# The first expert layer's chosen rows, normalised in their 64 slots and handed to the attention by a product

### What does this kernel compute?

```python
def _L0_ffn_ref(x, W_r, b_r, W1, b1, W2, b2, ...):      # K = 64 rows of each batch
    weights = x @ W_r + b_r
    topk_vals, topk_idx = jax.lax.top_k(weights, K)
    threshold = topk_vals[:, -1]
    sel_mask = weights > threshold
    xg = take(x, topk_idx)
    h = gelu(xg @ W1 + b1)
    blk = h @ W2 + b2
    gate = topk_vals > threshold
    vals = blk * (wg * gate)
    processed = zeros.at[topk_idx].add(vals)
    return processed + x * (~sel_mask)
x = L0_attn_a_x                                     # (4, 1024, 256)
x = x + _L0_attn_a_ref(_layernorm(x), ...)
x = x + _L0_ffn_ref(_layernorm(x), ...)             # expert layer a
x = x + _L0_attn_b_ref(_layernorm(x), ...)          # causal softmax attention
x = x + _L0_ffn_ref(_layernorm(x), ...)             # expert layer b
```

### Which lines change?

The expert rows are no longer added to `x` before the attention. `x` itself is gathered, with its mean and reciprocal deviation, and the gathered rows are normalised in the slots. `x` gets only the unchosen rows' `xn`, half by half. The four tiles of a half are normalised with a reciprocal deviation that is zero for chosen rows, and transposed by products with the identity; the chosen rows' new values are formed, normalised and split in their 64 slots, and one product with `scatT` adds them to the transposed tile. The values of the expert network join `x` through products in the banks of O. The fold of a query weight is split in two.

```diff
+            pass_on(0)
+            dve.wait_ge(rows_and_xgT_ready, 1)
+            nc.vector.tensor_scalar(xn_rows[:, :], xg_rows[:, 0:D], xg_rows[:, MEAN:MEAN + 1], xg_rows[:, RSTD:RSTD + 1],
+                                    ALU.subtract, ALU.mult).then_inc(slot_step, 1)
+            beside.moments_of(dve, 0)
+            beside.fold(dve, 0)
+            dve.wait_ge(other_ready, 1)
+            nc.vector.tensor_tensor(other_rows[mine, :], other_rows[mine, :], xg_rows[mine, 0:D], ALU.add).then_inc(slot_step, 1)
+            for n in range(2):
+                take_hidden(dve, n)
+            beside.normalise(dve, 0, range(ST))
+
+            dve.wait_ge(weights_taken, 1)
+            dve.wait_ge(blk_ready, 1)
+            dve.wait_ge(slot_step, 2)
+            nc.vector.scalar_tensor_tensor(new_rows[mine, :], ps_blk[mine, :], xg_weight[mine, 0:1], other_rows[mine, :],
+                                           ALU.mult, ALU.add).then_inc(slot_step, 1)
+            dve.wait_ge(other_ready, 2)
+            dve.wait_ge(slot_step, 3)
+            nc.vector.tensor_tensor(new_rows[mine, :], new_rows[mine, :], out_rows[mine, :], ALU.add).then_inc(slot_step, 1)
+            dve.wait_ge(slot_step, 4)
+            nc.vector.bn_stats(slot_stats[mine, :], new_rows[mine, :]).then_inc(slot_step, 1)
+            dve.wait_ge(slot_step, 5)
+            nc.vector.bn_aggr(slot_moments[mine, :], slot_stats[mine, :]).then_inc(slot_step, 1)
+            dve.wait_ge(slot_step, 6)
+            nc.vector.tensor_scalar(slot_var[mine, :], slot_moments[mine, 1:2], EPS, None, ALU.add).then_inc(slot_step, 1)
+            for dst in (value_rows[mine, :], vals_hi[mine, :]):
+                nc.vector.scalar_tensor_tensor(dst, ps_blk[mine, :], xg_weight[mine, 0:1], out_rows[mine, :], ALU.mult, ALU.add)\
+                    .then_inc(slot_step, 1)
+            dve.wait_ge(slot_root, 1)
+            for dst in (normed_rows[mine, :], vals_lo[mine, :]):
+                nc.vector.tensor_scalar(dst, new_rows[mine, :], slot_moments[mine, 0:1], slot_rstd[mine, 0:1], ALU.subtract, ALU.mult)\
+                    .then_inc(slot_step, 1)
+            dve.wait_ge(slot_step, 11)
+            nc.vector.tensor_tensor(vals_lo[other, :], normed_rows[mine, :], vals_lo[mine, :].bitcast(F32), ALU.subtract)\
+                .then_inc(beside.slots_normed, 1)
+            beside.fold(dve, 1)
+            nc.vector.tensor_tensor(vals_hi[other, :], value_rows[mine, :], vals_hi[mine, :].bitcast(F32), ALU.subtract)\
+                .then_inc(beside.values_ready, 1)
+            pass_on(1)
+            beside.moments_of(dve, 1)
...
-                    last = nc.tensor.matmul(ps_rows[rows, :], onehot[:, t + i, :], m.xn[:, t + i, :], start=t == 0, stop=t == T - 2)
-            last.then_inc(gathered, 1)
+                    src = m.xn[:, t + i, :] if beside is None else x[:, t + i, 0:WIDE]
+                    last = nc.tensor.matmul(ps_rows[rows, :], onehot[:, t + i, :], src, start=t == 0, stop=t == T - 2)
+                last.then_inc(gathered, 1)
...
     def root(self, pool, f, passed):
+
         pool.wait_ge(self.var_ready, f + 1)
         self.nc.gpsimd.tensor_tensor(self.rstd[:, f, :], self.var_eps[:, f, :], self.m.minus_half[:, 0:ST], ALU.pow)\
             .then_inc(self.rstd_ready, 1)
+        pool.wait_ge(self.rstd_ready, f + 1)
+        self.nc.gpsimd.tensor_tensor(self.rstd_left[:, f, :], self.rstd[:, f, :], passed[:, f * ST:(f + 1) * ST], ALU.mult)\
+            .then_inc(self.masked_ready, 1)
...
+            def turn(f, k, dst):
+
+                for i in range(ST):
+                    if k == 0:
+                        pe.wait_ge(w.xn_ready, f * ST + i + 1)
+                    nc.tensor.matmul(dst[:, i * P:(i + 1) * P], xn[:, f * ST + i, k * P:(k + 1) * P], ident[:, :], start=i == 0, stop=False)
+
+            def turn_slots(f, k, dst):
+
+                pe.wait_ge(w.scat_ready, f + 1)
+                pe.wait_ge(w.slots_normed, 1)
+                return nc.tensor.matmul(dst[:, :], places.vals_lo[:, k * P:(k + 1) * P], places.scatT[:, half_rows(f)], start=False, stop=True)
+
+            def scatter(dst, n, t):
+
+                nc.tensor.matmul(dst[:, n * D:(n + 1) * D], places.scatT[:, t * P:(t + 1) * P], places.vals_hi[:, :], start=n == 0, stop=False)
...
                 if kind == "X":
-                    for i in range(ST):
-                        if b == 0:
-                            pe.wait_ge(xn_ready, a * ST + i + 1)
-                        last = nc.tensor.transpose(dst[:, i * P:(i + 1) * P], xn[:, a * ST + i, b * P:(b + 1) * P], ident[:, :])
+                    if a:
+                        turn(a, b, dst)
+                    last = turn_slots(a, b, dst)
...
                 if kind == "O":
+                    if a == 0:
+                        pe.wait_ge(w.values_ready, 1)
+                        for n in range(2):
+                            scatter(dst, n, b + 2 * n)
...
+                    t = ST + i + 2 * n
+                    scatter(dst, n, t)
+                    nc.tensor.matmul(dst[:, n * D:(n + 1) * D], ident[:, :], x_sb[:, t, 0:D], start=False, stop=False)
...
+            for k in range(DK):
+                turn(0, k, ps_f[k])
+            pe.wait_ge(w.scat_ready, 1)
+            for _ in range(WARM_SLOTS):
+                nc.tensor.matmul(ps_b[0][:, 0:P], ones_b[:, :], ones_b[:, :], start=True, stop=True)
```

More of the change, by code:

```diff
@@ L1221, in layer1_inputs @@
             "wo": wo.reshape(D, HKV, GROUP, DH).transpose(1, 3, 2, 0).reshape(HKV, P, GROUP * D)}
-WARM_BACK, WARM_ADDS = 6, 58
+WARM_BACK, WARM_SLOTS = 6, 20
 class Places:
@@ L1240, in __init__ @@
         self.onehot = sb("onehot", [P, T, CAPACITY])
-        self.xg_rows = sb("xg_rows", [P, D])
+        self.xg_rows = sb("xg_rows", [P, XW])
         self.xgT = sb("xgT", [P, DK, CAPACITY])
@@ L1269, in select_ffn @@
         banks = [ctx.enter_context(nc.psum_tensor(f"bank{i}_{tag}", [P, 512], F32)) for i in range(8)]
-        ps_h, ps_hT, ps_out, ps_scat, ps_rows = banks[0:2], banks[2:4], banks[0:4], banks[4:6], banks[5][:, 0:D]
+        ps_h, ps_hT, ps_out, ps_scat = banks[0:2], banks[2:4], banks[0:4], banks[4:6]
+        WIDE = D if beside is None else RSTD + 1
+        ps_rows = banks[5][:, 0:WIDE]
         ps_pos, ps_weight = banks[6][:, 0:T], banks[6][:, 128:129]
@@ L1274, in select_ffn @@
         GROUPS = [slice(i * CAPACITY, (i + 1) * CAPACITY) for i in range(2)]
+        ps_blks = [ps_blk, ps_blk if beside is None else banks[2][:, 256:256 + CO]]
         PART = DFF // 4
@@ L1294, in select_ffn @@
         blk_ready = sem("blk_ready")
-        vals_high = sem("vals_high")
-        vals_ready = sem("vals_ready")
         passed_on = sem("passed_on")
-        out_ready = sem("out_ready")
-        added = sem("added")
-        stored = sem("stored")
+        if beside is None:
+            vals_high = sem("vals_high")
+            vals_ready = sem("vals_ready")
+            out_ready = sem("out_ready")
+            added = sem("added")
+            stored = sem("stored")
+        else:
+            xn_rows, other_rows, out_rows = (sb(name, [P, D]) for name in ("xn_rows", "other_rows", "out_rows"))
+            new_rows, normed_rows, value_rows = (sb(name, [P, D]) for name in ("new_rows", "normed_rows", "value_rows"))
+            slot_stats, slot_moments = sb("slot_stats", [P, 6]), sb("slot_moments", [P, 2])
+            slot_var, slot_rstd = sb("slot_var", [P, 1]), sb("slot_rstd", [P, 1])
+            slot_step = sem("slot_step")
+            slot_root = sem("slot_root")
+            other_ready = sem("other_ready")
+            beside.scat_ready = scat_ready
         def store(queue, i):
@@ L1318, in _, with take_hidden, pass_on_and_normalise, pass_on @@
                 sp.wait_ge(stored, ADDS * 16)
+        def take_hidden(dve, n):
+            dve.wait_ge(h_turned, n + 1)
+            nc.vector.tensor_copy(hT[:, n, :], ps_hT[n][:, 0:PART]).then_inc(hT_ready, 1)
+        def pass_on_and_normalise(dve):
+            mine, other = GROUPS
+            def pass_on(f):
+                for t in range(f * T // 2, (f + 1) * T // 2):
+                    dve.wait_ge(gathered, t // 2 + 1)
+                    last = nc.vector.scalar_tensor_tensor(x[:, t, 0:D], m.xn[:, t, 0:D], passed[:, t:t + 1], x[:, t, 0:D], ALU.mult, ALU.add)
+                last.then_inc(passed_on, 1)
+                dve.wait_ge(passed_on, f + 1)
+            pass_on(0)
[38 more added lines that the diff above has]
+            beside.moments_of(dve, 1)
@@ L1340, in _ @@
             dve.wait_ge(router.normed, len(router.arrivals))
+            if beside is not None:
+                pass_on_and_normalise(dve)
+                return
             for t in range(T):
@@ L1344, in _ @@
             last.then_inc(passed_on, 1)
-            if beside is not None:
-                beside.fold(dve)
             for n in range(2):
-                dve.wait_ge(h_turned, n + 1)
```

(90 more changed lines are left out.)

### Where does the old version spend its time?

One profiled execution on the slowest core, in us unless ns is written; L12 is line 12 of the kernel. 1 busy time (PEld: TensorE's weight loads), 2 busy tenths in 40 slices (PEclk: granted clock), 3 DMA queues, 4 the chain that ended last, 5 costly groups with the idle time before them and its releaser, 6 DMA issues.

```text
span 375.1 us, 6448 instructions; the slowest of 8 cores (371.0 to 375.1 us)
## 1 busy us (share of the span) xinstructions
PE 360.5 (96%) x2142; PEld 274.0 (73%) x2142; DVE 270.5 (72%) x653; ACT 224.4 (60%) x490; POOL 210.2 (56%) x216
## 2 busy tenths in 40 slices
PE   8999999999999999999999999999999999999996
PEld 7876877777778777877768767767665877766655
DVE  4696876687687677696678788876867667883663
ACT  1797766466655466657376664555155787894453
POOL 4368476457655456576556866574254759770520
PEclk9989999998999999999999999999999999999999
DMA  7990102007201001000000000036000000000001
GB/s 170 238 293 24 57 3 70 2 0 220 67 8 64 0 2 56 1 3 0 2 0 0 3 2 0 3 99 209 2 0 3 0 3 0 0 2 0 1 2 56
DMA packets 9381, 15.57 MB, mean 42 GB/s; under 512 B 2563, under 2 KB 6276, under 8 KB 9222
## 3 DMA queue, kind: packets, MB, share of 16 engines
q1 hardware_dynamic: 8806, 14.92, 13.6%
q10 hardware_dynamic: 544, 0.26, 0.2%
HBM read 14.65 MB, written 0.52 MB: 40 GB/s over the span
## 4 chain that ended last, share of the span: by engine, by line
PE 77%; DVE 8%; ACT 7%; issue 3%; DMA 3%; SPq 1%; POOL 0%; DVEq 0%; ACTq 0%; POOLq 0%
PE proj L1004 15%; PE ps_w L1115 12%; PE ps_o L1076 7%; PE ps_s L1055 7%; PE ps_o L1070 7%; PE ps_u L1089 5%; PE ps_y_c L2133 4%; DMA raw_v<-in_wv 3%; PE ps_b_c L2110 2%; PE ps_f_c L2041 2%; PE ps_f_c L2062 2%; DVE qT L592 1%; ACT probs_hi_c L1973 1%; PE ps_o L1123 1%; ACT probs_c L1971 1%
## 5 line engine op out<-in xcount | busy, mean ns | idle before, releaser
L920 POOL TENSOR_TENSOR swapped<-swapped,sin_sb 128x512 f32<-128x512 f32 x40 | 53.1, 1334 | 39.2 <-ACT swapped L796 39.1
L944 POOL TENSOR_TENSOR v_dec_lo<-v_dec,v_dec_hi 128x512 fp32r<-128x512 f32 x28 | 36.3, 1296 | 38.3 <-ACT v_dec_hi L831 38.1
L1004 PE MATMUL proj<-xnT_hi,wkq_hi 128*128 128x512 f32 x74 | 43.6, 589 | 0.1
L934 POOL TENSOR_TENSOR q_dec<-qT,outer_sb 128x512 f32<-128x512 f32 x28 | 41.0, 1465 | 4.1 <-DVE qT L592 2.5
L795 ACT ACTIVATE swapped<-proj 64x512 f32<-64x512 f32 x37 | 22.0, 595 | 27.4 <-PE proj L1004 27.3
L1924 POOL TENSOR_TENSOR probs_lo_c<-probs_c,probs_hi_c 128x512 fp32r<-128x512 f32 (+3 forms) x34 | 33.0, 996 | 9.5 <-ACT probs_hi_c L1973 9.3
L840 ACT ACTIVATE oT_hi<-ps_o 128x512 fp32r<-128x512 f32 x28 | 16.6, 594 | 33.0 <-PE ps_o L1076 33.0
L820 ACT ACTIVATE v_dec<-v_rows,vdecay_sb 128x128 f32<-128x128 f32 x112 | 35.6, 390 | 0.3
L592 DVE TENSOR_TENSOR qT<-qT,swapped 128x512 f32<-128x512 f32 x32 | 32.9, 1046 | 1.5 <-POOL swapped L920 1.4
L1055 PE MATMUL ps_s<-qT,kT 128*128 128x512 f32 x64 | 33.7, 608 | 0.1
L634 DVE TENSOR_TENSOR oT_lo<-ps_o,oT_hi 128x512 fp32r<-128x512 f32 x28 | 19.3, 689 | 19.7 <-ACT oT_hi L840 19.7
(11 more groups left out here) (337 smaller groups left out, 962.7 us busy)
## 6 DMA issues: line engine op xcount, KB each, us to landing
raw_wo<-in_wo SPq DMA_DIRECT2D x4, 512.0 KB, 3.5
w<-in_w SPq DMA_DIRECT2D x2, 1024.0 KB
raw_kq<-in_wkq SPq DMA_DIRECT2D x3, 640.0 KB, 4.0
x_sb<-in_x SPq DMA_DIRECT2D x4, 256.0 KB, 5.9
rope_c<-in_a_rope SPq DMA_DIRECT2D x1, 1024.0 KB, 7.6
decay_sb<-in_decay SPq DMA_DIRECT2D x1, 768.0 KB, 10.9
outer_sb<-in_outer SPq DMA_DIRECT2D x1, 768.0 KB, 11.4
sel_in_c<-in_a_sel SPq DMA_DIRECT2D x1, 768.0 KB, 7.0
```

Of the source, the lines that this page charges most:

```text
L920: nc.gpsimd.tensor_tensor(swapped[:, r % NSWAP, :], swapped[:, r % NSWAP, :], sin[:, f * HALF:(f + 1) * HALF], ALU.mult)\
L934: nc.gpsimd.tensor_tensor(q_dec[:, s % 2, :, :], qT[:, f, :, i * P:(i + 1) * P], outer[:, g * GROUP:(g + 1) * GROUP, :], ALU.mult).then_in ...
L944: nc.gpsimd.tensor_tensor(v_dec_lo[:, n % 2, :], v_dec[:, n % 2, :], v_dec_hi[:, n % 2, :].bitcast(F32), ALU.subtract)\
L1004: last = nc.tensor.matmul(dst, lhs(k, a), rhs(k, b), start=i == 0, stop=i == len(PRODUCTS) - 1)
```

### How long did it take before?

| | |
|---|---|
| median of three runs | 374.08 us (373.76 to 374.16) |
| profiled execution, time | 376.79 us |
| profiled execution, span of the slowest core | 375.1 us (cores 371.0 to 375.1) |
| PE busy | 360.5 us, 96% of the span |
| VectorE busy | 270.5 us, 72% |
| ScalarE busy | 224.4 us, 60% |
| GpSimd busy | 210.2 us, 56% |
| chain that ended last | PE 77%, VectorE 8%, ScalarE 7%, issue 3%, DMA 3% |

### Faster or slower?

Run time went up by 1.7%.

The changed kernel takes 380.07 us (380.02 to 380.41, four runs), beside 373.92 us for the kernel before: ratio 1.0166, 95% interval 1.0148 to 1.0184, or 6.15 us more. The profiled execution has a span of 378.6 us (cores 376.0 to 378.6). PE is busy for 358.9 us (95%), VectorE for 274.7, ScalarE for 224.8, GpSimd for 211.0. VectorE's share of the chain that ended last rose from 8% to 12%.

The account below looks back on a forecast made before the run. The prediction took VectorE, through half 1's chain at the hand-over from the first expert layer to the attention, to bind. 374.1 + 0.3 (that chain) + 0.4 (eight more PE products) = 374.8 us, range 372.8 to 376.4.

Parts of the forecast that it names:

- The expert product comes 0.3 us later: Hand-over from first expert layer to attention: one more VectorE step before the expert product makes it 0.3 us later.
- P starts near 264.2, some 3 us earlier: First projection after the expert product: half 0's chain gets shorter, so P starts near 264.2 instead of 267.36.
- Half 1's chain in VectorE's queue binds, and P's gain is lost in the wait for it: Hand-over to the attention: half 1's normalising in VectorE's queue doesn't get shorter, so P finishes early and waits.
- Plus 0.3 us there: End of half 1's chain, its last tiles turned: near 272.1 against 271.8 before, so plus 0.3 us.
- A wait of P costs only its length: Between P and half 1's turning: P finishes early and waits; the sum has no further term for this wait.
- Eight more products later, 0.4 us: Later on PE: eight more products of 256 columns, about 1 us, half in a tail with filler; 0.4 us added.

### Why was the prediction wrong?

The forecast was 374.8 us, within 372.8 to 376.4; measured were 380.07. The main cause is one VectorE operation, the tensor_scalar that normalises the gathered rows, put between their eviction and the product that transposes them. It started while GpSimd zeroed the tile `vals` with one instruction of 3.51 us, waited for its end, and took 3.02 us. TensorE stood still for 3.16 us, and its clock fell to 1.2 GHz for the first expert product. Put alone into the kernel before, as a plain copy of the gathered rows, that operation cost 5.60 us. Written in the changed kernel in a form that doesn't wait, it gave back only 2.9, because two smaller losses then came up in the new structure; they are told below.

Half 0 and half 1 are the first and the second four tiles, P the first projection of the attention, and the first K product the first one that lays out the keys. A tile is turned when it is transposed.

- *The expert product comes 0.3 us later.* This step failed: it came 6.0 us later on the slowest core, 4.7 to 6.2 over all cores. The step priced the new operation as one short VectorE step, without asking what GpSimd did beside it; the trace before shows the fill with 3.0 us left at the end of the rows' eviction (251.04 to 254.55 us, and 251.54). Written as a scalar_tensor_tensor the operation took 0.48 us under the same fill; with the fill cut into eight the tensor_scalar itself took 0.50. So of the 6.0 us some 2.5 are the wait. About 2.9 are the clock: with TensorE's gap filled and the stall kept, the product came 2.9 us earlier. The remaining 0.6 is the operation at its own length, with its hand-overs.
- The Trainium skill, "SBUF — State Buffer", section "Who interferes with whom", tells of this wait: VectorE and GpSimd have a pair of SBUF ports in common, tensor_scalar can take it in its two-port modes, whoever comes first holds it for the whole instruction, and a VectorE operation with two SBUF inputs isn't held up by a GpSimd instruction that only writes. The traces agree as far as they show it: 3.02 us behind one long fill, 0.50 beside short ones, 0.48 for the form with two inputs.
- *P starts near 264.2, some 3 us earlier.* From the end of the expert product to P took 9.5 us before and 5.7 after, so 3.8 us were gained there, and less the 0.6 of the new operation that is what was forecast. Against the 6.0 us of delay P still came 2.2 us later. With the stall taken away it came 2.0 us earlier than before: the path from the expert product to P took 6.8 us there, as VectorE reached the new rows later (see the wait in a second place below).
- *Half 1's chain in VectorE's queue binds, and P's gain is lost in the wait for it.* This held. From the expert product to the first K product took 16.2 us before and 16.0 after, though the path to P had got 3.8 us shorter. With the stall gone, moving 1.2 us of folding out of half 1's way left P's start where it was and brought half 1's last turn forward by 1.3 us. The time fell by 2.2 us, the clock behind the shorter wait included.
- *Plus 0.3 us there.* With the stall gone half 1's last turn was 1.1 us later than before, not 0.3: half 0's four tensor_scalars then met a GpSimd copy of 1.46 us (of `sel`), and took 2.48 us in place of 1.38. It is the same wait in a second place. From that turn to the first K product took 3.7 us at the full clock where it took 3.2 before. The forecast had put this at nothing; the two products with `scatT` that stand there now are 0.24 us each on the chain.
- *A wait of P costs only its length.* The prediction took this for granted. With the stall gone TensorE was busy for 0.72 us of 2.99 ahead of half 1, and the clock was 0.69 for the work behind it: 5.5 us against 3.9, both counted to 0.2 us behind the start of the first K product. Filling that wait saved 1.05 us. The clock fell there on seven of eight cores with the other form, on four of eight with the fill cut, on four of eight with TensorE's first gap filled, and on none in the changed kernel, with nearly the same wait (0.71 of 2.89). Why it fell in some and not in others stays open.
- *Eight more products later, 0.4 us.* From the first K product to the end took 0.6 us more, about as forecast.

With the other form and the wait ahead of half 1 filled the kernel takes 376.14 us. The 1.1 us that the copy of `sel` costs are still in it, so without them it would be near 375.0 by estimate. That is close to the forecast, partly by luck: half 1's turn would then be no later than before (0.3 was forecast), and the products behind it cost 0.5 (nothing was forecast). The least time measured, with the other form and the fold early, is 374.99 us, 1.3 more than before. No kernel here with the new structure was faster than the old one.

### What carries over to other kernels?

Before an operation is put on a critical path, look in the timeline at what GpSimd does in the same microseconds: a tensor_scalar from SBUF to SBUF waited until the one GpSimd instruction that ran had ended, and a scalar_tensor_tensor that does the same arithmetic didn't wait for a fill. Cut long GpSimd fills into pieces, or choose the other form, where VectorE's work is urgent. The other form was the better of the two here (377.19 us against 378.39): eight short fills take 0.44 us more than one long one, and what waits for GpSimd comes that much later. Then look again, as a stall that is gone lets operations meet others: here a copy stretched four tensor_scalars by 1.1 us. Count a wait of TensorE at more than its length: here 3.2 us of standing still cost another 2.9 at the lower clock. Filling products in that gap brought the expert product 2.9 us forward, and 1.3 of it reached the time.

### What did the runs show of the hardware that was not expected?

- A tensor_scalar of 128 x 256 fp32 took 0.35 to 0.41 us alone and 3.02 us beside one GpSimd memset of 128 x 4096 (3.51 us), and 0.50 where the memset was eight of 128 x 512 (3.95 us in all). Even one of 128 x 4 took 0.65 us beside the long memset, in place of 0.17.
- The same arithmetic as a scalar_tensor_tensor with a broadcast second input took 0.48 us under that memset.
- After 3.16 us without a product the granted clock was 0.5 for the next 5 us of work: 1.95 us of products took 3.68. "TensorE: Matmul & The Clock Gate" in the Trainium skill, section "What's actually happening", tells it the same way round: the lower rate is the default, and activity lifts it.
- The clock fell as well behind a stretch in which TensorE was busy for 0.72 of 2.99 us, on seven cores of eight, and in another kernel with 0.71 of 2.89 on none.
- When the clock fell differed by core in one execution. Behind the same 3.16 us of standing still, four small products took 1.09 us on five cores and 0.63 on three, and the sixteen products behind them 3.68 us on those five and 2.62 to 3.49 on the three.
